# A graph network on one core: attention's blocks written out, key tables shifted by parity, transfers of 125 and 111 rows cut in two

### Which function is being tuned?

```python
# layer 0: attention (x is 3125 x 128)
h = x @ kernel
score = leaky_relu(concat(h[src], h[dst]) @ kernel_attention, 0.2)
e = exp(clip(score, -2, 2))
alpha = e / (segment_sum(e, src)[src] + 1e-7)
x = layernorm(x + segment_sum(h[dst] * alpha, src))
# layer 1: messages
m = relu(relu(concat(x[src], x[dst]) @ Wm1 + bm1) @ Wm2 + bm2) @ Wm3 + bm3
agg = segment_sum(m, dst) / max(count(dst), 1)
x = layernorm(x + relu(concat(x, agg) @ Wn1 + bn1) @ Wn2 + bn2)
```

### What does the change do?

It does five things. Attention's 24 blocks in the loop are written out, so the turn number is a constant. On VectorE the loop over a window's tiles counts in a table whose second half is the first one shifted by one key, and the parity of the window's first tile is added to the bounds once, not at every tile; for this the third row of `edge_keys` becomes a shifted copy of the second. Transfers of 125 rows are issued as 112 and 13 rows (the counts of a window as 80 and 45), those of 111 rows as 96 and 15, with the semaphores' counts doubled. ScalarE's copy of the inverse counts moves ahead in its loop and one round later.

```diff
+LOAD_ROWS = ((0, 96), (96, REAL_ROWS))
+ROW_PARTS = ((0, 112), (112, BLK))
+ROWS_A = 16
...
-                sp.dma_start(tile[0:REAL_ROWS, :], lst[0:REAL_ROWS * EL].rearrange("(q n) -> q n", n=EL)).then_inc(edges_in, 16)
+                for a, z in LOAD_ROWS:
+                    sp.dma_start(tile[a:z, :], lst[a * EL:z * EL].rearrange("(q n) -> q n", n=EL)).then_inc(edges_in, 16)
...
-            sp.dma_start(T.x1[:, :, :], x.rearrange("(b n) f -> n b f", b=NBLK)).then_inc(loaded, 16)
+            for a, z in ROW_PARTS:
+                sp.dma_start(T.x1[a:z, :, :], x.rearrange("(b n) f -> n b f", b=NBLK)[a:z, :, :]).then_inc(loaded, 16)
...
+            step(dve.tensor_copy(T.edge_keys[:, 2, 0:KEYS - 1], T.edge_keys[:, 1, 1:KEYS]))
...
         def blocks(eng, body):
-            body(0, -1)
-            with eng.Fori(0, TURNS_A, 1) as t:
-                t = bounded(t, 0, TURNS_A - 1)
-                for v in range(BPT):
-                    body(t, v)
+            for v in range(-1, TURNS_A * BPT):
+                body(0, v)
...
-                    with eng.Fori(first + HEAD, end, TPT) as n:
-                        n = bounded(n, HEAD, TILES - 1 + HEAD)
+                    low, high = first + HEAD, end
+                    if shifted:
+                        odd = eng.snap((low & 1) * (KEYS - 1), min_val=0, max_val=KEYS - 1)
+                        low, high = low + odd, high + odd
+                    with eng.Fori(low, high, TPT) as n:
+                        n = bounded(n, HEAD, TILES - 1 + HEAD + (KEYS - 1 if shifted else 0))
...
-                    sp.dma_start(cnt[u * WIN:(u + 1) * WIN, (v + 1) % 2, :], stage[0:WM, w % 2, 0:SW]).then_inc(stage_out[w % 2], 16)
+                    sp.dma_start(cnt[u * WIN:u * WIN + ROWS_A, (v + 1) % 2, :], stage[0:ROWS_A * SBLK, w % 2, 0:SW]).then_inc(stage_out[w % 2], 16)
+                    sp.dma_start(cnt[u * WIN + ROWS_A:(u + 1) * WIN, (v + 1) % 2, :], stage[ROWS_A * SBLK:WM, w % 2, 0:SW]).then_inc(stage_out[w % 2], 16)
...
(the stores of table_a, table_b, scr_eye and out likewise, by ROW_PARTS)
...
+            src_keys = T.edge_keys[:, 1:3, :].rearrange("p c n -> p (c n)")
...
-                keys = block_keys[:, (v + 1) % 2, bass.ds(n + (n & 1) * (KEYS - 1), tiles)].rearrange("p (o s) -> p o s", o=1)
+                keys = block_keys[:, (v + 1) % 2, bass.ds(n, tiles)].rearrange("p (o s) -> p o s", o=1)
...
-                                      T.edge_keys[:, 1, bass.ds(n + s, 1)], None, ALU.is_equal).then_inc(ring_ready[s], 1)
+                                      src_keys[:, bass.ds(n + s, 1)], None, ALU.is_equal).then_inc(ring_ready[s], 1)
...
             for c in range(CH + 3):
+                if 2 <= c <= DCUTS + 1:
+                    a, z = some_nodes(c - 2)
+                    act.wait_ge(edges_summed, c - 1)
+                    act.activation(T.inv...[:, a:z, :], psD..., ACT.Copy).then_inc(edges_read, 1)
...
-                if 1 <= c <= DCUTS:
-                    a, z = some_nodes(c - 1)
-                    act.wait_ge(edges_summed, c)
-                    act.activation(T.inv...[:, a:z, :], psD..., ACT.Copy).then_inc(edges_read, 1)
```

More of the change, by code:

```diff
@@ L220, in _ @@
             sp.wait_ge(eye_ready, 1 + SBLK)
-            sp.dma_start(scr_eye.rearrange("(k p) n -> p k n", p=BLK), eye[:, :, :]).then_inc(eye_out, 16)
+            for a, z in ROW_PARTS:
+                sp.dma_start(scr_eye.rearrange("(k p) n -> p k n", p=BLK)[a:z, :, :], eye[a:z, :, :]).then_inc(eye_out, 16)
             sp.wait_ge(zpad_ready, 1)
             sp.dma_start(table_b[N:NPAD, :], zpad[:, :]).then_inc(zpad_out, 16)
-            sp.wait_ge(eye_out, 16)
+            sp.wait_ge(eye_out, 32)
             sp.wait_ge(dst16_out, 16)
@@ L231, in step @@
                 dve.wait_ge(step_done.sem, step_done.inc(ins))
-            dve.wait_ge(edges_in, 64)
+            dve.wait_ge(edges_in, 96)
             dve.tensor_copy(keys[:, 3, :], e_dst[:, :]).then_inc(keys_ready, 1)
@@ L310, in _ @@
                 last.then_inc(keys_turned, 1)
-            pe.wait_ge(loaded, 48)
+            pe.wait_ge(loaded, 64)
             pe.transpose(psT[0][:, 0:P], w_sb[:, :], T.ident[:, :]).then_inc(k_turned, 1)
@@ L486, in window_loads, with windows @@
             return load, tiles
-        def windows(eng, tag, head, tile, after):
+        def windows(eng, tag, head, tile, after, shifted):
             turn = eng.alloc_register(f"{tag}_turn")
@@ L514, in _ @@
             for s in range(2):
-                sp.sem_inc(stage_out[s], 16)
+                sp.sem_inc(stage_out[s], 32)
             def body(t, v):
@@ L534, in _ @@
                 sp.wait_ge(a_ready, g + 1)
-                sp.dma_start(table_a[rows, :].rearrange("(b p) h -> p b h", p=BLK), a_st[:, g % NB, 0:len(blks), :]).then_inc(a_out[g % NB], 16)
+                for p0, p1 in ROW_PARTS:
+                    sp.dma_start(table_a[rows, :].rearrange("(b p) h -> p b h", p=BLK)[p0:p1, :, :], a_st[p0:p1, g % NB, 0:len(blks), :]).then_inc(a_out[g % NB], 16)
                 sp.wait_ge(part_ready[2], g + 1)
-                sp.dma_start(table_b[rows, :].rearrange("(b p) h -> p b h", p=BLK),
-                             b_st[:, g % NB, 0:len(blks), :, :].rearrange("p b c h -> p b (c h)")).then_inc(b_out[g % NB], 16)
+                for p0, p1 in ROW_PARTS:
+                    sp.dma_start(table_b[rows, :].rearrange("(b p) h -> p b h", p=BLK)[p0:p1, :, :],
+                                 b_st[p0:p1, g % NB, 0:len(blks), :, :].rearrange("p b c h -> p b (c h)")).then_inc(b_out[g % NB], 16)
             for s in range(NB):
                 stores = (PAIRS - 1 - s) // NB + 1
-                sp.wait_ge(a_out[s], 16 * stores)
-                sp.wait_ge(b_out[s], 16 * stores)
+                sp.wait_ge(a_out[s], 32 * stores)
+                sp.wait_ge(b_out[s], 32 * stores)
         @block.gpsimd
@@ L634, in after @@
                 last.then_inc(window_summed, 1)
-            blocks(pe, windows(pe, "pe", head, tile, after))
+            blocks(pe, windows(pe, "pe", head, tile, after, False))
             pe.wait_ge(mask_ready, 4)
@@ L706, in body @@
                     act.wait_ge(window_summed, t * (BPT * WPB) + w + 3)
-                    act.wait_ge(stage_out[w % 2], t * (BPT * WPB * 8) + 16 * (w // 2) + 16)
+                    act.wait_ge(stage_out[w % 2], t * (BPT * WPB * 16) + 32 * (w // 2) + 32)
                     act.activation(stage[0:WME, w % 2, :].rearrange("p (k n) -> p k n", k=2), psC[w % 2][0:WME, :, 0:HALF], ACT.Copy,
@@ L718, in _ @@
             for c in range(CH + 3):
+                if 2 <= c <= DCUTS + 1:
+                    a, z = some_nodes(c - 2)
+                    act.wait_ge(edges_summed, c - 1)
+                    act.activation(T.inv.rearrange("p (w m) -> p m w", m=WIN)[:, a:z, :],
+                                   psD[:, 0:(z - a) * NWIN].rearrange("p (m w) -> p m w", w=NWIN), ACT.Copy).then_inc(edges_read, 1)
                 for g in pairs_of(c - 3):
@@ L730, in _ @@
                     act.activation(T.x1T[:, a:z], psX[:, 0:z - a], ACT.Copy).then_inc(x_copied, 1)
-                if 1 <= c <= DCUTS:
-                    a, z = some_nodes(c - 1)
-                    act.wait_ge(edges_summed, c)
-                    act.activation(T.inv.rearrange("p (w m) -> p m w", m=WIN)[:, a:z, :],
-                                   psD[:, 0:(z - a) * NWIN].rearrange("p (m w) -> p m w", w=NWIN), ACT.Copy).then_inc(edges_read, 1)
                 for g in pairs_of(c - 2):
@@ L743, in _ @@
                     if g >= NB:
-                        act.wait_ge(b_out[s], 16 * (g // NB))
+                        act.wait_ge(b_out[s], 32 * (g // NB))
                     act.activation(b_st[:, s, 0:i, 0, :], psC[g % 2][0:BLK, 1, 0:i * H].rearrange("p (b h) -> p b h", h=H), ACT.Copy).then_inc(part_ready[0], 1)
@@ L777, in weigh @@
                         stored = ((v + 1) * WPB - 1 - s) // 2 + 1
-                        dve.wait_ge(stage_out[s], t * (BPT * WPB * 8) + 16 * stored + 16)
+                        dve.wait_ge(stage_out[s], t * (BPT * WPB * 16) + 32 * stored + 32)
                     dve.wait_ge(exp_ready, t * BPT + v + 1)
@@ L796, in head @@
                 dve.wait_ge(window_summed, t * (BPT * WPB) + w + 1)
-                hot_rows(head_m[:, w % 2, :, :], first, v, u, HEAD).then_inc(head_ready, 1)
+                hot_rows(head_m[:, w % 2, :, :], first + (first & 1) * (KEYS - 1), v, u, HEAD).then_inc(head_ready, 1)
             def tile(n, now, slot, t, v, u):
@@ L814, in after @@
                     add_chunk(t, v, c)
-            blocks(dve, windows(dve, "dve", head, tile, after))
+            blocks(dve, windows(dve, "dve", head, tile, after, True))
             dve.wait_ge(nodes_summed, 1)
@@ L857, in tables @@
                 if g >= NB:
-                    dve.wait_ge(a_out[s], 16 * (g // NB))
+                    dve.wait_ge(a_out[s], 32 * (g // NB))
```

(5 more changed lines are left out.)

### Where does the old version spend its time?

How to read it: one execution, slowest core, us unless ns; L and a number is a source line. 1 busy time by engine, 2 the same in 40 slices (tenths; PEclk the granted TensorE clock), 3 DMA queues, 4 the chain that set the end, 5 groups by cost and what they waited for, 6 DMA issues and landing times.

```text
span 2082.7 us, 54661 instructions
## 1 busy us (share of the span) xinstructions
PE 1702.8 (82%) x15435; PEld 1485.3 (71%) x15436; DVE 1570.0 (75%) x3407; ACT 1252.1 (60%) x2294; POOL 1166.0 (56%) x1204
## 2 busy tenths in 40 slices
PE   5466777767676666662899999999999999999986
PEld 3244666555565555541799999999999999999974
DVE  4577878776565556651788888888888888888886
ACT  3114666667777677332576666676667676767641
POOL 3212345545455545211777777777777777777730
PEclk9799988988878778785899999999999999999999
DMA  2112333434444434123544554455445444544421
GB/s 73 32 33 65 94 105 109 117 107 122 113 122 117 120 116 127 55 76 92 147 138 140 139 140 139 139 139 140 138 138 139 139 138 138 140 139 138 139 62 31
DMA packets 138295, 235.98 MB, mean 113 GB/s; under 512 B 24569, under 2 KB 89165, under 8 KB 138230
## 3 DMA queue, kind: packets, MB, share of 16 engines
q0 software_dynamic: 49632, 142.89, 24.5%
q1 hardware_dynamic: 88598, 92.44, 15.4%
HBM read 185.52 MB, written 10.66 MB: 94 GB/s over the span
## 4 chain that ended last, share of the span: by engine, by line
PE 51%; DVE 1%; issue 1%; ACT 0%; DMA 0%; POOL 0%; ACTq 0%; DVEq 0%; POOLq 0%
PE ps L1188 9%; PE ps L1189 9%; PE ps L1194 9%; PE ps L1172 8%; PE psA L1206 6%; PE ps L1180 4%; PE ps L1167 4%; PE ps L927 1%; PE ps L938 0%; PE ps L935 0%; PE psA L946 0%; DVE x L999 0%; DMA ga<-table_a,idx 0%; ACT u L960 0%; DVE stats L1010 0%
## 5 line engine op out<-in xcount | busy, mean ns | idle before, releaser
L1143 POOL DMA_INDIRECT ga<-table_a,idx x784 | 774.5, 988 | 244.9 <-issue 195.9
L1188 PE MATMUL ps<-wm_hi,h_hi 128*128 128x256 f32 x1568 | 420.8, 302 | 0.2 <-ACT h_hi L1239 0.2
L1243 ACT ACTIVATE h<-ps 128x512 bf16<-128x512 f32 x392 | 234.0, 597 | 282.7 <-PE ps L1194 282.7
L1189 PE MATMUL ps<-wm_lo,h_hi 128*128 128x256 f32 x1568 | 384.2, 279 | 0.0
L571 POOL DMA_INDIRECT head_n<-scr_eye,row_at x250 | 288.6, 1154 | 140.8 <-POOL row_at L567 99.1
L1332 DVE SCALAR_TENSOR_TENSOR rest<-ps,h 128x512 f32<-128x512 f32 x392 | 269.6, 688 | 120.1 <-ACT h L1243 117.5
L1188 PEld LDWEIGHTS ps<-wm_hi,h_hi 128*128 128x128 f32 x1568 | 294.4, 188 | 23.5 <-ACT h_hi L1239 1.2
L1189 PEld LDWEIGHTS ps<-wm_lo,h_hi 128*128 128x128 f32 x1568 | 295.5, 188 | 1.6
L623 PE MATMUL psC<-ring_n,ring_m 128*126 x1180 | 241.5, 338 | 54.5 <-DVE ring_n L803 34.0
L1326 DVE SCALAR_TENSOR_TENSOR h_lo<-ps,h_hi 128x512 fp32r<-128x512 f32 x392 | 264.3, 692 | 3.5 <-ACT h_hi L1239 3.5
L708 ACT ACTIVATE stage<-psC 126x626 f32<-126x626 f32 x125 | 86.1, 689 | 300.5 <-PE psC L632 292.7
(11 more groups left out here) (190 smaller groups left out, 2780.0 us busy)
## 6 DMA issues: line engine op xcount, KB each, us to landing
cnt<-stage SPq DMA_DIRECT2D x125, 305.2 KB
dstb<-scr_dst SPq DMA_DIRECT2D x196, 126.0 KB
ga<-table_a,idx POOLq DMA_INDIRECT x784, 2.9
bw<-table_b SPq DMA_DIRECT2D x196, 63.0 KB
table_b<-cnt SPq DMA_DIRECT2D x12, 375.0 KB
head_n<-scr_eye,row_at POOLq DMA_INDIRECT x250, 4.5
table_a<-pr SPq DMA_DIRECT2D x12, 250.0 KB
x<-in_x SPq DMA_DIRECT2D x1, 1562.5 KB
```

Source lines behind the costliest of these rows:

```text
L1143: pool.indirect_dma_start(ga[:, u, k, :], None, table_a, bass.IndirectOffsetOnAxis(ap=idx[:, u, k:k + 1], axis=0)).then_inc(gathered[u][k] ...
L1188: pe.matmul(ps2[q][:, t % 2, :], hi, w_hi[:, k, :], start=False, stop=True, skip_group_check=True)
L1189: pe.matmul(ps2[q][:, t % 2, :], hi, w_lo[:, k, :], start=False, stop=True, skip_group_check=True)
```

### How fast was the old version?

| | |
|---|---|
| time, median of 3 | 2083.1 us |
| the profiled execution | 2084.37 us, span 2082.7 us |
| TensorE busy | 1702.8 us (82%) |
| VectorE busy | 1570.0 us (75%) |
| ScalarE busy | 1252.1 us (60%) |
| GpSimd busy | 1166.0 us (56%) |
| TensorE clock granted, mean | 0.921 |

### What was expected?

The prediction took the order of VectorE's work in attention, with no engine full, to set the pace. Terms of 42, 28, about 10 and 8 us sum to 88: 2083 - 88 = 1995 us, range 1940 to 2050.

### Did it help?

Faster: a run takes 4.3% less time than it did.

The changed kernel takes 1995.1 us (median of 4 runs, 1991.16 to 2004.53) against 2087.2 us before: 92 us less, a ratio of 0.957 with a 95% interval of 0.952 to 0.963. The prediction's 1995 us is met, but not by its terms: the match is luck.

The account below looks back on a forecast made before the run.

Parts of the forecast that it names:

- 70 us from attention: Attention, about 130 to 885 us: the share of the predicted saving given to it, 70 us.
- 10 from the tables: The stage that writes the tables: the share of the predicted saving given to it, 10 us.
- Counts transfer: Attention, transfer of a window's counts: issued as 80 and 45 rows, each wait some 3 us shorter; 42 of 67.5 us saved.
- Issue idle: Attention, VectorE idle ahead of heads' and tiles' one-hot rows: written-out blocks and shifted counter save 28 of 113 us.
- Table stores: Stores of the tables, transfers of 125 rows with 26.2 us of waits: about 10 us should go.
- ScalarE's moved copy: ScalarE's copy of the inverse counts, moved ahead and one round later: counted as nothing.
- Edge load: Setup, edge load, a transfer of 111 rows with 16.2 us of waits: about 8 us should go.
- The way to a slower end: Attention: fetching longer written-out code stalls 3 us in each of 24 blocks, giving 2155 us; slower by over 1%: 0.06.

### Why the total was right and its terms were not

The changed kernel takes 1995.1 us against 2087.2, where 1995 was forecast. The main cause lies in the stage in which the tables are written, 127.5 us before and 84.1 after: the kernel with only the table stores cut and ScalarE's copy moved took 2041.7 us against 2085.9, 44 of the 92 us. Attention gave 36.6 us, the setup 5.1. The forecast had 70 us from attention and 10 from the tables; that its total was met is luck, as its errors cancelled. It also let attention run to about 885 us, where its last weighing starts at 862: the 23 us between are the tables'.

- **Counts transfer, forecast at 42 us.** With that transfer alone cut into 80 and 45 rows the kernel took 2064.2 us against 2086.6: 22 us less, half the term. The step that failed is what the cut takes off one transfer. The forecast said 3 us: it set the 7 us from ScalarE's staging copy to the weighing beside a 256 KB load that landed 3.7 us after its issue. But of 7.02 us on average only 4.38 were packets; the rest lies ahead of the first packet and behind the last, and the cut does not shorten that. In the changed kernel the packets took 3.29 us, the end behind them 1.41 in place of 0.74, and the whole 6.44: 0.6 us less, not 3. More packets were under way at once (8.7 on average in place of 4.3, with this edit alone), but each took longer, 204 ns in place of 131, and the DMA engines were busy 0.61 of the time in place of 0.39 for 4% more bytes per second. Over 24 blocks 0.6 us would make 14 us, near the 16.8 us that attention lost with this edit alone, but the same sum fails elsewhere. With written-out blocks and constant window bounds the cut takes 0.3 us off that time (6.61 to 6.30 on average), 7 us over 24 blocks, and attention lost 18.7 us (771.6 to 752.9). So by which path the cut helps attention stays open. VectorE's wait did not shrink with the gain (67.5 to 59.6 us with this edit alone; 75.9 us in the changed kernel). It may be part of a loop, in which the next block's counts follow from this block's work, so that a shorter transfer shortens the period and leaves the wait. That is argued, not tested.
- **Issue idle, forecast at 28 us.** The written-out blocks alone saved 15.4 us (2071.2 against 2086.6). The loop with parity moved out of the tiles, alone, cost 6.7 us (2092.6 against 2085.9), and taking it out of the changed kernel left 1990.9 us. So the term was 15 us from the blocks and nothing from the tables. The idle itself was a poor measure. With the window bounds as constants the idle ahead of the heads fell from 26.2 to 3.9 us and the time did not move (2070.9 against 2071.2).
- **Table stores, forecast at 10 us.** Stores of 112 and 13 rows alone saved 27.6 us. The forecast saw the 26.2 us that ScalarE waited for the stores and took under half of it as gain. But nearly the whole wait was on the path: with the cut stores alone it fell from 26.2 to 1.7 us and the stage by 22.6 us. Each such wait also held VectorE behind it (37.9 us of waits for that copy before, 25.4 with the cut stores alone) and TensorE (35.1 us of waits for another of ScalarE's copies, then 19.9).
- **ScalarE's moved copy, forecast at nothing.** Alone it is nothing (ratio 1.001, 0.999 to 1.003): the 35.3 us that ScalarE waited for TensorE at the copy turned into waits for the stores, 50.2 us for 26.2, and for TensorE one copy later, 15.2 us. With the stores split too it is worth 16.6 us (44.2 less 27.6). A part of that can be TensorE's clock, which rose from 0.73 to 0.83 of full speed in that stage: the tables' matmuls took 25.8 us in place of 35.3. Parts of a change that lie on one engine's order of work can't be costed one by one; this one was left out of the sum as if it could.
- **Edge load, forecast at 8 us.** The wait fell from 16.2 to 7.8 us, and the first head started 5.1 us sooner. The setup's split transfers were not tried alone.
- **The way to a slower end,** code fetched as it runs, did not come: the written-out blocks alone were faster, though the profile's two instruction queues moved 0.96 MB in place of 0.66.

The parts measured alone or in the pair, with the setup's 5.1 us by the marks, add to 80 us (15.4 + 22.4 + 44.2 - 6.7 + 5.1), 12 less than the whole. Which parts help each other in attention, or how much of the 12 is scatter, stays open. So does what holds attention's pace: behind VectorE's wait at the weighing two things end almost together, in one block of the changed kernel the counts at 513.43 us and ScalarE's first step of the next block at 512.82 us. Putting the step that needs ScalarE's (the leaky one) ahead of the weighing moved the wait, and the time stayed within noise (1989.9 us); the weighing a window later did not help either (2005.6 us).

### What carries over to other kernels?

Read a stage by its order of work: add up the waits that one engine meets one after the other in a round, and try an edit that removes one of them both alone and with the other: moving the copy alone only fed the wait for the stores, while cutting the stores alone came off the time. A long wait on a transfer does not say what a faster transfer gives: split it first into the time ahead of the first packet, the packets, and the time behind the last, for the cut shortened only the packets here (4.38 to 3.29 us of 7.02). In a stage that TensorE's clock bears on, look at the granted clock too before a gain is put down to the edit alone. A total that is met proves no term; stage marks of both traces show at once which terms were wrong.

### What did the runs show of the hardware?

- Cutting the table stores of 125 rows into 112 and 13, alone, took 22.6 us off the tables' stage, and ScalarE's wait for them fell from 26.2 to 1.7 us. The Trainium skill, "DMA: Bandwidth & Descriptors", section "Why a DMA increments its semaphore by 16 and not by 1", says that a transfer uses the largest number of engines up to 16 that divides the slowest dimension of both sides; by that rule, an estimate, 125 rows go over 5 engines and 112 over 16. The counts transfers agree with it in direction: whole, of 125 rows, they had 4.3 packets under way on average, cut into 80 and 45 rows 8.7. No row here counts the engines of one transfer.
- The gain of a spread transfer was small in attention: the counts landed 0.6 us sooner of 7.02. Their packets took 204 ns each in place of 131, the gathers' packets beside them 412 in place of 288, and 1.41 us passed between a transfer's last packet and the weighing in place of 0.74.
- VectorE's register loads of the window table stalled it up to 3.6 us (written-out blocks, transfer whole); without the loads no such idle exceeded 0.5 us, and the kernel took 2070.9 us in place of 2071.2.
